# Recommender tower: Gram matmuls of two samples in place of four, with fewer copies out of PSUM and a new order of stages

**Profiler page.** The page is one execution under the profiler, slowest core; times in us unless marked ns, Lnnn a source line. Parts: engine busy times, 40 slices in busy tenths (PEclk is TensorE's granted clock), DMA queues, the critical chain, the costliest instruction groups (busy, mean ns, idle before and its releaser), DMA issues. The chain is left out here.

```text
span 129.9 us, 2056 instructions
## 1 busy us (share of the span) xinstructions
PE 105.5 (81%) x618; PEld 88.4 (68%) x618; DVE 78.9 (61%) x232; ACT 88.4 (68%) x210; POOL 78.5 (60%) x78
## 2 busy tenths in 40 slices
PE   6929983959989896877689999728999898896691
PEld 6917862738668576777577899515899668885670
DVE  5189529768969660757489995670047831878502
ACT  3057599999999973999989599553058944973130
POOL 1778877887878887877778878777778600000000
PEclk9996899999999999999999999997799999999999
DMA  1799999969899612211212112112212100000000
GB/s 52 228 254 311 268 357 259 262 172 228 247 268 334 150 39 49 61 49 52 58 43 66 40 40 59 42 43 64 52 51 62 42 20 0 0 5 0 0 0 1
DMA packets 6716, 14.06 MB, mean 108 GB/s; under 512 B 2217, under 2 KB 2986, under 8 KB 6706
## 3 DMA queue, kind: packets, MB, share of 16 engines
q1 hardware_dynamic: 4338, 9.08, 25.7%
q0 software_dynamic: 2368, 4.85, 13.9%
HBM read 13.93 MB, written 0.00 MB: 107 GB/s over the span
## 5 line engine op out<-in xcount | busy, mean ns | idle before, releaser
L418 POOL DMA_INDIRECT rows<-tbl,index x74 | 78.3, 1058 | 24.6 <-issue 21.9
L557 DVE COPY Z<-psum 32x56 f32<-32x56 f32 (+1 forms) x128 | 27.7, 216 | 21.9 <-PE psum L685 18.1
L426 ACT ACTIVATE XT<-psum 128x512 f32<-128x512 f32 (+2 forms) x34 | 32.6, 1060 | 4.6 <-PE psum L661 3.6
L685 PE MATMUL psum<-XT 128*128 128x112 f32 x256 | 31.2, 276 | 5.1 <-ACT XT L426 4.0
L426 ACT ACTIVATE Z<-psum 32x56 f32<-32x56 f32 (+1 forms) x128 | 26.4, 206 | 12.9 <-PE psum L685 10.1
L685 PEld LDWEIGHTS psum<-XT 128*128 128x128 f32 x256 | 29.7, 192 | 6.8 <-ACT XT L426 5.0
L527 DVE TENSOR_SCALAR onehot_dve<-onehot_ids,row_id 125x512 fp32r<-125x512 int32 (+1 forms) x60 | 23.7, 463 | 3.3 <-DMA onehot_ids<-ids_by_table 3.2
L643 PE MATMUL psum<-onehot_dve,table_hi 125*128 125x512 f32 (+1 forms) x60 | 19.3, 394 | 6.0 <-ACT table_hi L426 5.9
L643 PE MATMUL psum<-onehot_dve,table_lo 125*128 125x512 f32 (+1 forms) x60 | 20.0, 410 | 1.4 <-DVE table_lo L502 1.3
L643 PEld LDWEIGHTS psum<-onehot_dve,table_hi 125*128 125x128 f32 x60 | 10.7, 190 | 9.0 <-ACT table_hi L426 6.7
L661 PE MATMUL psum<-ident,rows 128*128 128x128 f32 x74 | 11.7, 276 | 5.8 <-DMA rows<-tbl,index 3.0
(11 more groups left out here) (43 smaller groups left out, 83.4 us busy)
## 6 DMA issues: line engine op xcount, KB each, us to landing
tables_raw<-tbl SPq DMA_DIRECT2D x4, 560.0 KB
onehot_ids<-ids_by_table SPq DMA_DIRECT2D x8, 256.0 KB, 6.7
tables_raw<-tbl SPq DMA_DIRECT2D x4, 448.0 KB
rows<-tbl,index POOLq DMA_INDIRECT x74, 2.6
w_raw<-w_pairs SPq DMA_DIRECT2D x1, 768.0 KB, 7.1
w1d<-w_dense SPq DMA_DIRECT2D x1, 512.0 KB, 6.1
w2s<-w SPq DMA_DIRECT2D x1, 512.0 KB
tables_raw<-tbl SPq DMA_DIRECT2D x4, 65.0 KB
```

The costliest lines, as they stand in the source:

```text
L418: pool.indirect_dma_start(rows[:, t % 2, k, :], None, tables[f], bass.IndirectOffsetOnAxis(ap=index[:, t, f:f + 1], axis=0),).then_inc(gat ...
L426: return nc.scalar.activation(dst, src, ACT.Copy)
L557: nc.vector.tensor_copy(*pair_block(batch, i, j)).then_inc(pairs_dve, 1)
L685: last = nc.tensor.matmul(psum[:, bank + q // 4, q % 4 * P:q % 4 * P + 4 * COLS], quad, quad[:, :, 0:COLS], start=True, stop=True)
```

**Old kernel.**

- median of 3 runs: 131.39 us (131.12 to 132.52)
- the profiled execution: its own time: 131.73 us
- its span: 129.9 us
- PE busy: 105.5 us (81%)
- ACT busy: 88.4 us (68%)
- DVE busy: 78.9 us (61%)
- POOL busy: 78.5 us (60%)
- Gram matmuls (L685), 256 records: 31.2 us busy
- copies PSUM to Z: DVE 128, ACT 128: 27.7 and 26.4 us busy
- copies PSUM to XT, ACT 34: 32.6 us busy

**Reference program.**

```python
e = jnp.stack([tbl_0[ids[:, 0]], ..., tbl_25[ids[:, 25]]], axis=1)      # 512 x 26 x 128
combined = jnp.concatenate([dense[:, None, :], e], axis=1)              # 512 x 27 x 128
interactions = jnp.einsum('bfd,bgd->bfg', combined, combined)
z = jnp.concatenate([dense, interactions[:, _TRIU_I, _TRIU_J]], axis=1) # 128 + 351
h = jnp.concatenate([z, dense], axis=1)
h = jnp.maximum(h @ W_top1 + b_top1, 0.0)                               # 512
h = jnp.maximum(h @ W_top2 + b_top2, 0.0)                               # 256
y = h @ W_top3
```

**Change tried.** A Gram matmul takes two samples: 64 columns of weights against 56. Two of them, for samples i = 0, 1 and i = 2, 3 of a four, go to PSUM partitions 0 to 63 and 64 to 127. XT holds its samples in runs of four, sample innermost, so a slot's four samples lie side by side, and the Gram reads both operands at a stride of four floats. A whole tile's Gram stays in four PSUM banks, and is emptied by 16 copies (8 on either engine) of 4 times as many elements; only the last tile is cut, into two halves (before: three quarters and one). The samples of a tile lie in plain order. SCHEDULE is one list with a new order; a first layer now comes before the last groups of the next tile, and nothing of tile 2 stands behind tile 3's last group.

```diff
-BATCH = 32
-BATCHES = [(t, s) for t in range(TILES) for s in range(0, P, BATCH)]
-SIDE = P // 4
-QUADS = BATCH // 4
+RUN = 4
+FOURS = P // (4 * RUN)
...
-    return [(0, SIDE - QUADS), (SIDE - QUADS, SIDE)] if t == LAST else [(0, SIDE)]
+    return [(0, P // 2), (P // 2, P)] if t == LAST else [(0, P)]
...
-SCHEDULE = [
-    "gram0 weights1 next0 next_out0 gram1 next1 next2 next_out1 weights2 next_out2 gram2 "
-    "next3 next_out3 next4 next_out4 weights3 gram3 parts0",
-    "gram0 next0 next_out0 split gram1 make0 prev_one prev_relu next1 next_out1 prev_bias "
-    "gram2 next2 next_out2 prev_hidden make1 gram3 lookup next3 next_out3 prev_two parts0 "
-    "next4 next_out4",
-    "gram0 next0 next_out0 prev_bias prev_one prev_relu gram1 gram2 prev_hidden next1 gram3 "
-    "next_out1 parts0 prev_two next2 next_out2",
-    "rows3 prev_one rows4 rows_out3 rows_out4 prev_relu gram0 prev_hidden gram1 gram2 parts0 gram3 "
-    "parts1 prev_bias prev_two one0 one1 hidden0 bias hidden1 two",
-]
+SCHEDULE = (
+    "weights1 gram0.0 rows1.0 weights2 rows1.1 rows1.2 weights3 parts0.0 rows1.3 one0 relu0 rows1.4 "
+    "gram1.0 split7 make7.0 hidden0 parts1.0 bias0 two0 one1 relu1 make7.1 lookup7 "
+    "rows2.0 hidden1 rows2.1 bias1 two1 rows2.2 rows2.3 rows2.4 gram2.0 rows3.0 parts2.0 rows3.1 one2 relu2 "
+    "rows3.2 hidden2 bias2 two2 rows3.3 rows3.4 "
+    "gram3.0 gram3.1 parts3.0 parts3.1 one3 relu3 one4 relu4 hidden3 bias3 hidden4 two3"
+)
...
-        XT = sb("XT", [P, TILES, P, SLOTS])
+        XT = sb("XT", [P, TILES, P // RUN, SLOTS, RUN])
...
+        grams = gram.rearrange("p b n -> p (b n)").rearrange("p (b n) -> p b n", b=FOURS)[:, :, 0:RUN * 2 * COLS]
+        grams = grams.rearrange("p b (r e c) -> p b r e c", r=RUN, e=2)
...
+        def pair_block(t, x, i, j):
+            p0, p1 = part_pieces(t)[x]
+            n, b0, b1 = rows_of(j), p0 // (4 * RUN), p1 // (4 * RUN)
+            src = grams[32 * i:32 * i + n, b0:b1, :, i % 2, :].rearrange("p b r (m x) -> p x m b r", x=4)
+            dst = Z[32 * j:32 * j + n, t % 2, :, p0:p1].rearrange("p m (b i r) -> p i m b r", i=4, r=RUN)
+            return dst[:, i, :, :, :], src[:, j, :, :, :]
...
-                    for q in range(QUADS):
-                        quad = XT[:, t, s0 + 4 * q:s0 + 4 * q + 4, :]
-                        last = nc.tensor.matmul(psum[:, bank + q // 4, q % 4 * P:q % 4 * P + 4 * COLS],
-                                                quad, quad[:, :, 0:COLS], start=True, stop=True)
+                    for b in range(p0 // (4 * RUN), p1 // (4 * RUN)):
+                        for r in range(RUN):
+                            for i in (0, 2):
+                                two = XT[:, t, 4 * b + i:4 * b + i + 2, :, r]
+                                last = nc.tensor.matmul(grams[32 * i:32 * i + 64, b, r, :, :],
+                                                        two.rearrange("d e s -> d (e s)"), two[:, :, 0:COLS],
+                                                        start=True, stop=True)
```

More of the change, by code:

```diff
@@ L153, in order @@
             steps += [("rows", 0, i - 1), ("out", "rows", 0, i - 1)]
[L154 to L177, removed]
+    for word in SCHEDULE.split():
+        name = word.rstrip("0123456789.")
+        at = [int(x) for x in word[len(name):].split(".")]
+        if name == "lookup":
+            steps += [("onehot", *at), ("out", "onehot", *at)]
+            continue
+        steps += [(name, *at)]
+        if name == "gram":
+            steps += [("pairs", *at)]
+        elif name in ("rows", "hidden"):
+            steps += [("out", name, *at)]
     return steps
@@ L219, in tower @@
         Zp = [sb(f"Z_{x}", [P, 2, CHUNKS, P], f32r) for x in "hl"]
-        denseT = [sb(f"denseT_{x}", [P, TILES, 4, SIDE], f32r) for x in "hl"]
+        denseT = [sb(f"denseT_{x}", [P, TILES, P], f32r) for x in "hl"]
         w1p = [sb(f"w1p_{x}", [P, CHUNKS, H1], f32r) for x in "hl"]
@@ L234, in tower @@
         gram, featT = psum[:, 0:4, :], psum[:, 4:6, :]
+        grams = gram.rearrange("p b n -> p (b n)").rearrange("p (b n) -> p b n", b=FOURS)[:, :, 0:RUN * 2 * COLS]
+        grams = grams.rearrange("p b (r e c) -> p b r e c", r=RUN, e=2)
         ps1 = [psum[:, 6, :]] * LAST
-        ps1 += [gram[:, 2 + half, 0:H1 // 2] for half in range(2)]
+        ps1 += [psum[:, 6, 0:H1 // 2], gram[:, 0, 0:H1 // 2]]
         ps2 = psum[:, 7, 0:H2]
@@ L313, in bank_to_XT @@
                 src = featT[:, banks.index(bank) % 2, 0:(TILES - PARTLY_FROM) * P]
-                return (XT[:, PARTLY_FROM:TILES, :, SLOTS_GATHERED[-1]], src.rearrange("d (t p) -> d t p", p=P))
+                return (XT[:, PARTLY_FROM:TILES, :, SLOTS_GATHERED[-1], :],
+                        src.rearrange("d (t q r) -> d t q r", t=TILES - PARTLY_FROM, r=RUN))
             if bank[0] == "onehot":
                 src = gram[:, bank[1] % 4, :]
-                return XT[:, :, :, SLOTS_ONEHOT[bank[1]]], src.rearrange("d (t p) -> d t p", t=TILES)
+                return XT[:, :, :, SLOTS_ONEHOT[bank[1]], :], src.rearrange("d (t q r) -> d t q r", t=TILES, r=RUN)
             src = featT[:, banks.index(bank) % 2, :]
             if bank[0] == "dense":
-                return XT[:, :, :, SLOT_DENSE], src.rearrange("d (t p) -> d t p", t=TILES)
+                return XT[:, :, :, SLOT_DENSE, :], src.rearrange("d (t q r) -> d t q r", t=TILES, r=RUN)
             _, t, g = bank
@@ L323, in bank_to_XT @@
             s = SLOTS_GATHERED[GROUPS[g][0]]
-            return (XT[:, t, :, s:s + k].rearrange("d p s -> d s p"),
-                    src[:, 0:k * P].rearrange("d (s p) -> d s p", s=k))
+            return XT[:, t, :, s:s + k, :], src[:, 0:k * P].rearrange("d (s q r) -> d q s r", s=k, r=RUN)
         def repeats_of(bank):
@@ L331, in repeats_of, with pairs_done @@
                 slot = SLOTS_ONEHOT[bank[1]]
[L332 to L354, removed]
+            return [(XT[:, :, :, s, :], bank_to_XT(bank)[1]) for s in REPEATS.get(slot, [])]
+        def pairs_done(t, x):
+            return PAIR_COPIES * (PARTS_UP_TO[t] + x + 1)
+        def pair_block(t, x, i, j):
[4 more added lines that the diff above has]
+            return dst[:, i, :, :, :], src[:, j, :, :, :]
         weights = [((w1_summed, 1), w1s[0][:, :], w1s[1][:, :], w1d[:, 0, :])]
@@ L466, in _ @@
                     if a[0] == "dense":
-                        copy(denseT[0][:, :, :, :], by_side(src)).then_inc(dense_hi, 1)
+                        copy(denseT[0][:, :, :], featT[:, 0, :].rearrange("d (t p) -> d t p", t=TILES)).then_inc(dense_hi, 1)
                     for repeat in repeats_of(tuple(a)):
@@ L477, in _ @@
                 elif step == "pairs":
-                    batch, = a
-                    t = BATCHES[batch][0]
+                    t, x = a
                     if t < 2:
@@ L485, in _ @@
                         act.wait_ge(Zlo_ready, PARTS_UP_TO[t - 1])
-                    act.wait_ge(gram_ready, batch + 1)
+                    act.wait_ge(gram_ready, PARTS_UP_TO[t] + x + 1)
                     for i in I_ACT:
                         for j in range(4):
-                            copy(*pair_block(batch, i, j)).then_inc(pairs_act, 1)
+                            copy(*pair_block(t, x, i, j)).then_inc(pairs_act, 1)
                 elif step == "relu":
@@ L532, in _ @@
                     dve.wait_ge(featT_act, 1)
-                    low(denseT[1][:, :, :, :], by_side(featT[:, 0, :].rearrange("d (t p) -> d t p", t=TILES)),
-                        denseT[0][:, :, :, :]).then_inc(dense_lo, 1)
+                    low(denseT[1][:, :, :], featT[:, 0, :].rearrange("d (t p) -> d t p", t=TILES),
+                        denseT[0][:, :, :]).then_inc(dense_lo, 1)
                 elif step == "weights":
@@ L553, in _ @@
                         dve.wait_ge(Zlo_ready, PARTS_UP_TO[t - 1])
-                    dve.wait_ge(gram_ready, batch + 1)
+                    dve.wait_ge(gram_ready, PARTS_UP_TO[t] + x + 1)
                     for i in I_DVE:
                         for j in range(4):
-                            nc.vector.tensor_copy(*pair_block(batch, i, j)).then_inc(pairs_dve, 1)
+                            nc.vector.tensor_copy(*pair_block(t, x, i, j)).then_inc(pairs_dve, 1)
                 elif step == "parts":
@@ L562, in _ @@
                     done = PARTS_UP_TO[t] + x
-                    q0, q1 = part_pieces(t)[x]
-                    batches = 4 * t + q1 // QUADS
+                    p0, p1 = part_pieces(t)[x]
                     if done == 0:
                         dve.wait_ge(mask_loaded, 16)
-                    dve.wait_ge(pairs_act, PAIR_COPIES * batches)
-                    dve.wait_ge(pairs_dve, PAIR_COPIES * batches)
+                    dve.wait_ge(pairs_act, pairs_done(t, x))
+                    dve.wait_ge(pairs_dve, pairs_done(t, x))
                     if t >= 2:
                         dve.wait_ge(ps1_ready, t - 1)
[L571 to L574, removed]
```

(31 more changed lines are left out.)

**Forecast.** The gathers and the tail after them were taken as the bound: last Gram from 106.2 to 114.0 us, copies to 116.4, Z_l at 117.8, then 8.5: span 126.3, time near 127.8, predicted 127.0, range 123.3 to 130.8.

**Effect.** New time over old: 1.122, so slower.

The changed kernel takes 147.24 us (median of four runs, 146.19 to 148.35); the kernel before, beside it, 131.25. The ratio is 1.122 (95% interval 1.113 to 1.131): 12% slower. Of several runs of one kernel, a ratio with an interval uses those within 1.5% of the fastest. The profiled execution took 146.19 us, with a span of 144.1.

A forecast was written before the change was run, and what follows sets the result against it.

The forecast's parts named there:

- The step that failed: Before the tail: gathers, left alone, put the last rows in SBUF near 105.0 us; anything saved earlier only becomes waiting.
- The step after it: Last two transposes on TensorE: they follow the last landing, so the last Gram starts near 106.2 us, a gain of 1.6.
- The tail: From the last Gram's start near 106.2 us to the end of the span at 126.3.
- the Gram (7.7 forecast): Last tile's Gram on TensorE: same 7.7 us, in two halves of 3.85, done at 110.1 and 114.0.
- the last eight copies: Copies after the last Gram half: 0.27 us each for 112 elements, 2.4 us with gaps, done at 116.4.
- Z_l, the last input of the first layer: After the last copies: four operations on half a tile take about 1.4 us, ready at 117.8, before at 121.4.
- the last layers: What follows Z_l to the end of the span: stays at 8.5 us.
- A Gram record with half the columns costs half: Gram matmuls on TensorE: twice as many records at 0.06 us each, against 0.12 before.
- The strongest way to the other side: Tail's Gram: 64-column records cost as much as 128, or XT's stride slows reads; 15.4 us, time 135; slower by over 1% 0.13.
- The hope that two matmuls in different columns of the array overlap: Gram on TensorE: two matmuls in different array columns may partly overlap, saving up to 3 us more.
- the lean from 127.8 to 127.0: Final time: leaning a little towards overlapping matmuls, the prediction was 127.0 us instead of near 127.8.

**Why the prediction was wrong.**

The main cause of the 12% is the new order of the stages. With the order alone put into the old kernel, a tile's four Gram batches in one piece as the new list has them, the time was 151.9 us (a ratio of 1.160 to the kernel before, interval 1.146 to 1.174). With the changed kernel kept and its order alone put otherwise, its two fastest runs took 134.8 and 136.3 us, where the changed kernel takes 147.2 and the two fastest runs of the kernel before, beside them, took 130.5 and 131.7.

- **The step that failed** is the first: "The change leaves the gathers alone, so what it saves before that moment only becomes waiting. Only the tail counts." It held the gathers for the bound after the change because they were near it before, and put the last Gram at 106.2 us, right behind the landing of the last rows. The gathers did end as forecast (the last one started at 103.42 us), but TensorE came to their transposes only at 118.18, and the Gram started at 119.90: 13.7 us late. The step after it, that now "the transposes can follow the landing", didn't hold either, and the list itself says so: it puts tile 2's first and second layer ahead of tile 3's last two groups. Even in another order of the changed kernel, with the same last words of the list and the last gather landed near 105.9 (2.6 us after its start), they ran at 108.14, right behind that second layer. The forecast had priced the removed and the cheaper work of each engine, and not asked whether, in the new list, the engines still work at the same time.
- **Why they don't.** Each engine goes through one list in order. In the new one a whole tile's Gram (7.92 us) comes before ScalarE's and VectorE's copies of it (2.9 and 3.35 us); the next tile's copies to XT and the weight splits stand behind these copies, the merging behind the splits, the first layer behind the merging, and the next Gram's last transposes behind the first layer. From Gram 0 to Gram 1 (the Grams of tiles 0 and 1) that makes 22.0 us, where the kernel before took 13.3, with TensorE idle 2.7 us in one place. From Gram 1 to Gram 2 it makes 28.8 us, before 20.0: TensorE waits 3.8 us behind the copies of Gram 1, and both layers of tile 1 now stand ahead of tile 2's last transposes. These two stretches, 8.7 and 8.8 us longer, are the delay; Gram 0 started 3.4 us earlier than before, and 2.0 us came back behind Gram 2. With the first layer of tile 0 moved behind Gram 1, two words of the list, Gram 1 started 6.15 us earlier, the last Gram 5.64 us earlier, and the time was 140.8 us. With more transposes and weight splits moved ahead of the Grams as well, the distance from Gram 0 to Gram 1 was 13.0 us, and the last Gram started at 109.85. In the old list a tile's Gram was four batches of 2 us with other stages between them, in two sets of banks, and from Gram 0 to the last Gram TensorE waited for another engine at most 1.2 us at a time.
- **The clock.** The forecast took the full clock throughout. After TensorE's waits of 2.7 to 4.7 us the granted clock fell to the lower of its two levels (1.2 in place of 2.4 GHz), and matmuls of 512 columns came 0.43 us apart in place of 0.23. With matmuls of ones put into those waits the clock stayed at 1.00, and the time was 140.6 us: the distances from Gram 0 to 1, from 2 to 3 and from Gram 3 to the end shrank by 2.2, 1.1 and 2.6 us, 5.9 in all, and that from Gram 1 to 2 stayed at 28.8. The Trainium skill, in "TensorE: Matmul & The Clock Gate", section "What's actually happening", says that an idle TensorE falls back to half clock; by that rule a wait costs a second time in what runs behind it, and the trace agrees (0.77 of the full clock from Gram 0 to Gram 1, where the same stretch with those matmuls of ones shows 1.00).
- **The tail.** Forecast: 20.1 us from the last Gram to the end of the span; measured 24.2. The pieces were right: 7.92 us for the Gram (7.7 forecast), 2.41 us for the last eight copies (2.4). Two terms were missed. The list puts the merging of the first half behind the copies of the second half, so VectorE does both halves' merging one after the other, from 130.37, and Z_l, the last input of the first layer, is ready 13.1 us after the Gram's start in place of 11.6. And the last layers, forecast at 8.5 us, took 11.1, most of it at the lower clock. With the clock kept, the last layers took 8.5 us again (131.25 to 139.7) and the whole tail 21.6.
- **What was right.** A Gram record with half the columns costs half: 7.92 us for 128 records, 0.062 each, against 0.121 (16 records in 1.94 us). The strongest way to the other side, a record that costs as much as before or a slow stride of 16 bytes, did not happen; the loss came from elsewhere, and it came out larger than the time named for that way. The Trainium skill has both behaviours: "TensorE: Matmul & The Clock Gate", section "LDWEIGHTS (loading the stationary operand)", says that a weight load costs by its columns, and "SBUF — State Buffer", section "Door 1: The DMA port swizzle", that four fp32 is as far as one can stride for free. The trace agrees with both as far as it goes: 0.062 us a record at a stride of four floats, with the columns of weights and those that move past them halved together. The hope that two matmuls in different columns of the array overlap was not borne out: half the columns cost half the time and no less, so the 3 us that it might have saved, and the lean from 127.8 to 127.0, had nothing behind them.
- **The new Gram is a gain in one and the same order, and only that is shown.** In the new order the old Gram, with its old copies to XT, gave a ratio of 1.160, the new one 1.122. With its stages put in the other order the changed kernel still came out about 3% behind the kernel before (134.8 and 136.3 us against 130.5 and 131.7). What these 3% are is not settled by a run, and the new Gram in the old order was not run; the trace of the other order shows the last Gram 2.0 us later than before, with tile 2's second layer ahead of the last transposes, and a tail 0.9 us longer.

**What to carry to other kernels.**

A profile's bound (here the gathers, close ahead of TensorE) stays the bound only if the new list lets every engine reach its next piece in time; when a change fuses small steps into large ones and reorders them, follow one whole period of the list, engine by engine, before pricing its parts. In a kernel whose engines work through one list in order, try the next tile's transposes and Gram ahead of this tile's dependent layers: here one such move of two words was worth about 6 us. 26 us less work on ScalarE didn't shorten this kernel while its engines waited for the end of the step that the work was gathered into.

**What the runs showed of the hardware.**

The clock doesn't always fall at once. Before 58.17 us TensorE had been idle 2.70 us, and the transposes that follow already run at the lower clock (0.71 us for four weight loads, 0.42 at the full one). Before 110.76 it had been idle 3.79 us; the next first-layer matmuls came 0.34 and 0.23 us apart, and only from 111.92 on 0.43 apart, though TensorE was busy by then. The lower clock doesn't cost every matmul: with the stages in the other order, Gram 1 ran its first 3 us at a granted clock of 0.54 and took 7.92 us, as long as Gram 1 of the changed kernel at 1.00, while matmuls of 512 columns came 0.43 us apart in place of 0.23. Writing XT in runs of four floats made a copy of 512 elements take 0.60 us, where single floats 128 bytes apart had taken 1.05; that took 14.8 us of work from ScalarE (32.6 to 17.8).
